# Order of VectorE's one-hots and adds within a slot of a graph and feed-forward kernel

### What is the reference?

```python
def gnn(input, heads, tails, rel, W_self, b_self, W_rel, b_rel):
    h_self = input @ W_self.T + b_self
    H_all = jnp.einsum('rod,nd->rno', W_rel, input) + b_rel[:, None, :]   # 16 projections
    agg = (segment_sum(H_all[rel, tails], heads, num_segments=N)
           + segment_sum(H_all[rel + R, heads], tails, num_segments=N))
    return relu(h_self + agg)

def ffn(x, W):                       # one of 8 matrices for each row, by the bin of its first feature
    memf = sum(x[..., 0][..., None] > BINS, axis=-1)
    out = sum over k of (memf == k)[:, None] * (x @ W[k])
    return out

x = x + gnn(layernorm(x), src, dst, edge_type, ...)
x = x + ffn(layernorm(x), W)
```

### Which lines change?

In the slots of the projections VectorE first made all one-hots of the next slot's entries and then all adds of this slot's. Now it alternates: one one-hot of the next slot, one add of this slot, and so on; where one list is longer, its last element stands alone. Everything before these two loops in a slot, and the loop after the projections, stays.

```diff
+import itertools
...
             for t in range(2 * TILES):
...
                 if t == TILES:
                     dve.wait_ge(acc_zero, 1)
-                for e in slot_entries(t + 1):
-                    list_hots(e)
-                for e in slot_entries(t):
-                    add_entry(e)
+                for hot, added in itertools.zip_longest(slot_entries(t + 1), slot_entries(t)):
+                    if hot is not None:
+                        list_hots(hot)
+                    if added is not None:
+                        add_entry(added)
```

### What did one profiled run look like?

How to read it: one execution, slowest core, us unless ns; L and a number is a source line. 1 busy time by engine, 2 the same in 40 slices (tenths; PEclk the granted TensorE clock), 3 DMA queues, 4 the chain that set the end, 5 groups by cost and what they waited for, 6 DMA issues and landing times.

```text
span 2475.4 us, 43758 instructions
## 1 busy us (share of the span) xinstructions
PE 2039.5 (82%) x9500; PEld 947.5 (38%) x9500; DVE 1802.3 (73%) x4147; ACT 1004.5 (41%) x2131; POOL 1315.4 (53%) x1336
## 2 busy tenths in 40 slices
PE   3699989999999999989999987888777666656178
PEld 2344445444444444444444443333222222222044
DVE  6567887987777777777788867878888555455742
ACT  5555556545554544544345423424334100000242
POOL 1000000006766666666777757777777777777264
PEclk9999999999999999999999999999999888688579
DMA  9333223337777777777888866676767777776664
GB/s 345 115 119 116 102 95 107 109 123 233 249 226 244 232 229 232 227 223 216 265 264 260 252 200 203 201 208 186 206 202 203 237 223 234 222 232 203 223 227 150
DMA packets 213807, 503.94 MB, mean 204 GB/s; under 512 B 29382, under 2 KB 62150, under 8 KB 213571
## 3 DMA queue, kind: packets, MB, share of 16 engines
q0 software_dynamic: 106432, 348.09, 47.2%
q10 hardware_dynamic: 86256, 113.01, 12.9%
q1 hardware_dynamic: 20882, 40.08, 4.6%
HBM read 401.57 MB, written 101.71 MB: 203 GB/s over the span
## 4 chain that ended last, share of the span: by engine, by line
PE 47%; POOL 19%; DVE 15%; issue 10%; ACT 3%; DMA 3%; DVEq 1%; ACTq 1%; SPq 1%; POOLq 0%
POOL gath L416 19%; PE bank L702 15%; PE bank L667 8%; PE bank L668 8%; PE bank L669 8%; PE bank L681 4%; DVE trow L1093 3%; DVE gath L923 2%; DVE acc L1087 1%; DVE gath L930 1%; DVE ohc L1054 1%; DVE mov L1059 1%; ACT trow L526 1%; DMA gath<-table,gidx 1%; DVE ohr L1051 1%
## 5 line engine op out<-in xcount | busy, mean ns | idle before, releaser
L416 POOL DMA_INDIRECT gath<-table,gidx x1252 | 1227.3, 980 | 1002.9 <-DMA table<-trow 521.8
L702 PE MATMUL bank<-gath,oh 128*128 x3112 | 827.2, 404 | 255.1 <-SPq L354 150.5
L1087 DVE SCALAR_TENSOR_TENSOR acc<-bank,ex,acc 128x512 f32 x778 | 583.6, 750 | 253.1 <-PE bank L702 197.4
L702 PEld LDWEIGHTS bank<-gath,oh 128*128 128x128 f16 x3112 | 313.4, 101 | 705.7 <-issue 497.1
L667 PE MATMUL bank<-big 128*128 128x512 f16 x1360 | 519.2, 382 | 1.6 <-DVE big L1040 1.6
L668 PE MATMUL bank<-big 128*128 128x512 f16 x1360 | 518.8, 381 | 0.0
L669 PE MATMUL bank<-big 128*128 128x512 f16 x1360 | 518.6, 381 | 0.0
L519 ACT ACTIVATE bank<-bias,ex 128x512 f32<-128x512 f32 x340 | 234.5, 690 | 338.9 <-DVE trow L1093 235.7
L526 ACT ACTIVATE trow<-bank 128x512 f16<-128x512 f32 x320 | 188.7, 590 | 274.7 <-PE bank L669 271.8
L1093 DVE SCALAR_TENSOR_TENSOR trow<-bank,trow 128x512 f16<-128x512 f32 x320 | 219.7, 687 | 103.2 <-ACT trow L526 99.3
L540 ACT ACTIVATE mov<-ohc,big 128x156 f16<-128x156 f16 (+1 forms) x626 | 213.9, 413 | 196.6 <-DVE ohc L1054 196.1
(11 more groups left out here) (205 smaller groups left out, 1197.4 us busy)
## 6 DMA issues: line engine op xcount, KB each, us to landing
table<-trow ACTq DMA_DIRECT2D x320, 256.0 KB, 2.3
gath<-table,gidx POOLq DMA_INDIRECT x1252, 3.9
big<-in_L_gnn_W_rel SPq DMA_DIRECT2D x16, 1024.0 KB, 7.0
wstage<-in_L_gnn_W_rel ACTq DMA_DIRECT2D x60, 256.0 KB, 3.1
big<-in_L_ffn_W ACTq DMA_DIRECT2D x8, 1024.0 KB, 5.6
ffn_rows<-acc SPq DMA_DIRECT2D x20, 256.0 KB, 2.0
ffn_rows<-trow SPq DMA_DIRECT2D x20, 256.0 KB, 2.0
gath<-in_x SPq DMA_DIRECT2D x19, 256.0 KB, 2.9
```

What stands on the lines that cost most here:

```text
L416: pool.indirect_dma_start(out=gath[:, v * 2 * D:(v + 1) * 2 * D], out_offset=None, in_=table[d].ap(), in_offset=bass.IndirectOffsetOnAxis( ...
L702: mm = nc.tensor.matmul(ps, oh[:, e % HOTS, v * P:(v + 1) * P], gath[:, bass.ds(rows_at + (2 * v + h) * D, D)], start=(v == 0 and h == 0), ...
L1087: V.scalar_tensor_tensor(out=tile, in0=ag[e % 3][:, :], scalar=agg_scale, in1=tile, op0=ALU.mult, op1=ALU.add).then_inc(agg_read, 1)
```

### How long did it take before?

| what | value |
|---|---|
| time, median of 3 runs | 2477.42 us (2474.92 to 2479.7) |
| the profiled execution | 2477.21 us, span 2475.4 us |
| busy share of the span | PE 82%, DVE 73%, POOL 53%, ACT 41% |
| the chain that ended last, by engine | PE 47%, POOL 19%, DVE 15%, issue 10%, ACT 3%, DMA 3% |
| adds of the entries (DVE) | 778, 750 ns each |
| one-hots of the entries (DVE) | 778, 290 ns each |
| products of the entries (PE) | 3112 matmuls, 827.2 us busy |
| gathers (POOL) | 1252, 980 ns each |
| first and last add of an entry | 582.7 and 2299.6 us |

### Did it help?

About level: a run takes 0.34% less time than it did.

The changed kernel takes 2470.28 us (median of 7 runs, 2466.73 to 2470.99) against 2477.42 us before: ratio 0.9966, 95% interval 0.9954 to 0.9977. It is faster by 7 us by the medians and 8 us by the ratio, half of the 15 us forecast. The profiled execution has a span of 2465.4 us, 10.0 us less than before; the profiled pair lies a little further apart than the medians.

A forecast was written before the change was run, and what follows sets the result against it. The prediction took TensorE to bound the kernel from 583 to 1480 us. Savings of 13 us from TensorE's waits and 2 us from code one-hots gave 2477 - 15 = 2462 us, range 2446 to 2480.

The forecast's parts named there:

- TensorE bounds the stage: From 583 to 1480 us TensorE bounds the kernel: busy 184.20 of 200 us, against 152.50 for VectorE.
- VectorE's gaps are mostly off the path: Projection slots: most of VectorE's idle time is not on the path; TensorE waited for it 19.5 us directly.
- filling VectorE's gaps: Projection slots: alternating removes up to 86 us of VectorE's idle time, about half a microsecond in each of 157 slots.
- The main term: Projection slots: two thirds of TensorE's 19.5 us of waits for one-hots and adds go, 13 us.
- the one slot that the prediction read: Slot where TensorE idles 1.37 us until about 1006 us: the first add frees the bank 0.2 to 0.3 us sooner.
- The second term: One-hots of the codes start sooner, saving 2 us.
- the stage's gain reaches the end: The second direction's gathers wait for the last projections, so an earlier stage end reaches the kernel's end whole.
- The way to the other side: Projection slots: one-hots behind waiting adds come late, some 0.15 us per slot, about 2500 us; chance of slower 0.12.

### Why was the prediction half right?

The cause of the measured gain: in a slot of the projections, VectorE's first add frees the PSUM bank that TensorE needs three entries later, and before the change all one-hots of the next slot stood ahead of it. With one one-hot ahead it starts on average 0.97 instead of 1.69 us after the start of the slot's 16-bit split of a projection ("row split"), and TensorE's idle time that ends with a bank falls from 25.8 to 13.1 us in the stage, that is in the slots 163 to 319, which hold the 389 entries. This time is counted from the starts of matmuls, less the 0.216 us that they keep when nothing holds them. TensorE's queue bears it out: it was held ahead of an entry 104 times before and 45 times after, and each hold ended within 0.06 us of the end of an add. With the first add alone moved, and the order otherwise as before, the kernel took 2470.42 us (ratio 0.9966), the same as the full alternation (2470.28 us, 0.9966).

- That TensorE bounds the stage and VectorE's gaps are mostly off the path: right. VectorE's gaps, between adds and ahead of one-hots, shrank by 47.2 us (86.1 to 38.9) and the stage by 9.0 us. With half of the columns added, which takes VectorE far more work off, the kernel gained only 0.45%.
- That filling VectorE's gaps would itself be part of the gain: not borne out. With the first add alone moved, the one-hots' gaps were as before (37.1 against 36.4 us) and the gain was whole. With one one-hot ahead of all adds, the gaps of both kinds stayed (47.4 and 50.5 us), and the waits for banks fell as far, to 12.9 us, though late one-hots made that kernel slower. Alternation begun with an add left no add waiting for an add, 69.9 us of gaps in place of 86.1, and was slower than before (1.0029).
- The main term, 13 us: the prediction took two thirds of the 19.5 us in which the profile's rows show TensorE waiting for one-hots (13.2 us) and adds (6.3 us). The mechanism is right, the account wrong. Those rows hardly changed (19.5 to 19.7 us). Counted from matmul starts, waits for banks fell by 12.7 us, near the 13, but gaps ended by neither bank nor one-hot rose from 32.5 to 35.7 us, so the gaps ahead of entries shrank by 9.9 us in all (61.7 to 51.8). In the one slot that the prediction read, TensorE's idle time fell by 0.2 us (1.37 to 1.17), the low end of its 0.2 to 0.3 us.
- The second term, 2 us for one-hots of the codes that start sooner: nothing. TensorE had no gap ahead of the permutations before the change (0.0 us), so there was nothing to gain.
- That the stage's gain reaches the end: right, within 2 to 3 us. The stage was 9.0 us shorter, its last row split 7.8 us earlier and the profiled span 10.0 us less. With alternation begun with an add, a stage longer by 9.9 us gave a span longer by 9.8 us; with one one-hot ahead of all adds it was 19.1 and 17.3 us.
- The sum was thus 15 us where 7 to 8 us were measured, and 10 us in a second comparison of the same two kernels (2478.95 and 2468.50 us, ratio 0.9959). Both terms were too large: 2 us that weren't there, and about 3 us given back at other gaps of the same entries. In 6 of those other gaps before and 14 after, TensorE's queue had loaded a register for over 0.6 us in place of 0.3, which fits the time given back.
- The way to the other side, one-hots that come late behind adds: not in this order, but real. With one one-hot per add and a one-hot first, waits for one-hots stayed at 2.6 us. One place later, with the add first, they cost 36.3 us, where VectorE's register loads were slow too, as the prediction had feared; with all adds first they cost 93.1 us. The prediction put this at 2500 us with a chance of 0.12; it lay only one place away, and that the tested order stayed clear of it was not worked out beforehand.

Where the remaining idle time is: over 200 us at the end of the stage had no gaps before the change either (0.0 us from 1300 to 1400 us), so no order could gain there. Elsewhere 32.5 us before and 35.7 us after go to the second or third entry of a slot. Most of these start 0.4 to 0.6 us late although bank and one-hot are ready. The rows name SyncE's signal that gathered rows arrived (16.2 us before), but TensorE's queue was not held there: its wait for rows and bank took 51 ns, the shortest in the trace. In most of these gaps the entry before had been held, and the queue, having lost its lead, still has to read the number of gathered pairs into a register (L694 before, median 0.30 us). That this reading is the cause of the gaps is taken from the trace and wasn't tried.

### What carries over to other kernels?

When one engine serves another with two kinds of work in a fixed order, ask of each piece when the other engine needs it: the gain lay in the one add that freed a buffer, and one piece moved too far cost more than the whole change gave. Filling the gaps of an engine that isn't the bottleneck was worth nothing by itself here. Add up a pipelined engine's idle time from its starts, since the rows of waits for banks and one-hots stood still here (19.5 and 19.7 us) while 9.9 us of idle time went, and look for the release that came last, whatever name the row gives: here the wait in TensorE's own queue told it, which ended 0.04 us after the add while the row named a one-hot.

### What did the runs show of the hardware?

A register load under a running add isn't always hidden. VectorE's loads of the tile number, from 583 to 1460 us, before and after:

```profile
L1071 DVEq TENSOR_LOAD <-hot_at x377: 298/302/909, 586.5 to 1456.1; - x189
```

```profile
L1072 DVEq TENSOR_LOAD <-hot_at x383: 296/304/1058, 583.3 to 1458.3; - x192
```

The columns are shortest, median and longest in ns. Median and minimum are alike, but 2 loads took over 0.6 us before and 45 after, all of the 45 beside an add; the loads sum to 117.9 and 146.6 us. After the change, 30% of VectorE's loads whose first 0.3 us overlapped an add took over 0.5 us, and none of those that did not; for TensorE's loads it was 38% and 1%, but before the change 15% and 18%, so the add alone doesn't explain them. With alternation begun with an add it was 64% and 2% of VectorE's loads, and the one-hots' gaps were 69.9 us. Such loads fit the one-hots' gaps that alternation left, 21.8 us. What makes such a load slow stays open. The Trainium skill, "DMA: Bandwidth & Descriptors", section "Latency and other measured facts", gives a floor of about 600 ns for `tensor_load`; here, before the change, the median is 302 ns and the shortest 298 ns, and the measurement decides.
